# Down product of a sparse MLP by one level of Strassen's algorithm, with its weight sums made two stages earlier, and a routed product rearranged as a pipeline over batches

## The diff under test

In the sparse MLP the down product of a pair (256 rows, 2752 hidden columns, 1024 outputs) becomes seven block products over halves (128 rows, 1376 hidden columns as 11 chunks, 512 outputs). GpSimd makes four sums of the transposed activations; VectorE and GpSimd combine the seven products. The weight ring has 7 buffers. The sums of down weights are made by GpSimd during local attention, one piece for each of its 16 batches, from pieces that are loaded and stored again. The places of the counts around the first gate, the transposes and x change too. Local attention loads its constants in another order and divides its outputs in two halves. The routed product transposes x of the next batch between the two halves of the base product of this one.

```diff
+                def load_pieces(b):
+                    if not is_first(b):
+                        sp.wait_ge(sums_stored, 16 * b)
+                    sp.dma_start(pieces[:, :, :], columns_of(w_down, b)).then_inc(pieces_full, 16)
+                def store_sums(b):
+                    sp.wait_ge(sums_made, b + 1)
+                    sp.dma_start(columns_of(w_down_sums, b), pieces[:, :, :]).then_inc(sums_stored, 16)
+                each_batch(sp, every)
...
+                def piece_sums(b):
+                    b11, b12, b21, b22 = (pieces[:, k, :] for k in range(4))
+                    pool.wait_ge(pieces_full, 16 * (b + 1))
+                    nc.gpsimd.tensor_tensor(b11, b12, b11, ALU.subtract)
+                    pool.drain()
+                    nc.gpsimd.tensor_tensor(b12, b22, b12, ALU.subtract)
+                    pool.drain()
+                    nc.gpsimd.tensor_tensor(b22, b22, b11, ALU.subtract)
+                    pool.drain()
+                    nc.gpsimd.tensor_tensor(b21, b21, b22, ALU.subtract)
+                    pool.drain().then_inc(sums_made, 1)
+                def step(b, it, p, last):
+                    if not last:
+                        pool.wait_ge(norm.var_ready[p], it + 2)
+                        norm_power(nc, norm.st[:, p, :], norm.nhalf[:, :]).then_inc(norm.rstd_ready[p], 1)
+                    piece_sums(b)
+                each_batch(pool, step)
...
                     v.wait_ge(rsum_ready, b + 1)
-                    whole = o[:, p, :, :, :].rearrange("p i e q -> p (i e q)")
-                    nc.vector.tensor_tensor(whole, whole, rsum[:, p, :, :].rearrange("p i n -> p (i n)"), ALU.mult)
-                    v.drain().then_inc(o_ready, 1)
+                    for h in range(2):
+                        part = o[:, p, 8 * h:8 * (h + 1), :, :].rearrange("p i e q -> p (i e q)")
+                        nc.vector.tensor_tensor(part, part, rsum[:, p, 2 * h:2 * h + 2, :].rearrange("p i n -> p (i n)"),
+                                                ALU.mult).then_inc(o_ready, 1)
...
-DOWN = [(c, 0, D) for c in range(20)] + [(c, h * BANK, BANK) for c in (20, 21) for h in range(2)]
-RING = 8
+HALF_I = I // 2
+CHUNKS = [(c, min(P, HALF_I - c)) for c in range(0, HALF_I, P)]
+NCH = len(CHUNKS)
+H11, H12, H21, H22, HS3 = range(5)
+D1, D7, D2, D4, D5, D6, D3 = range(7)
+DOWN_PRODUCTS = [(H11, ("block", 0)), (HS3, ("sum", 1)), (H12, ("block", 2)), (H22, ("sum", 2)), (H21, ("sum", 0)),
+                 (H11, ("sum", 3)), (H12, ("block", 3))]
+DOWN_BANK = [0, 1, 2, 3, 0, 1, 2]
+SUMS_READY = {D7: 1, D5: 2, D6: 3, D3: 4}
+PER_PRODUCT = (NCH + 1) // 2
+DOWN = [(k, c, min(2, NCH - c)) for k in range(len(DOWN_PRODUCTS)) for c in range(0, NCH, 2)]
+Y_TAKES = 6
+RING = 7
 LOADS = 2 * LOADS_W + len(DOWN)
 assert LOADS % RING == 0
 T_U2, T_11, T_U3, T_22, T_V, T_21, T_12 = range(1, 8)
 NT = 7
 TAKEN_AT = {P6: T_U2, P7: T_U3, P5: T_V, P2: T_11, P4: T_21, P3: T_12}
 assert NP * STEPS % 4 == 0
-TURNS = [(g, p) for g in range(6) for p in range(2)]
+GROUPS_H = [(k, g) for k in range(2) for g in range(0, NCH, 4)]
+TURNS = [(g, p) for g in GROUPS_H for p in range(2)]
+assert len(TURNS) == 12
 EARLY = 8
 TURN_IN_UP = {1: (0, 1), 2: (2, 3), 3: (4, 5, 6, 7)}
-TURN_AT_DOWN = 5
-X_AT_DOWN = 13
+TURN_AT_DOWN = D1
+X_AT_DOWN = D2
+SECOND_TURNED = 2
+COUNTS_FIRST = 3
 COUNTS_EARLY = 28
 COUNTS_BEHIND_FIRST = 17
 COUNTS_IN_UP = 3
+COUNTS_BEFORE_TURNS = 2
+COUNTS_BEFORE_X = 3
...
-        first_up = sT[:, :, :, :].rearrange("p a c t -> p a (c t)")
+        first_up = sT[:, 0:4, :, :].rearrange("p (a k) c t -> p a (k c t)", a=2)
+        y1, yV, yU = (u[:, :, :].rearrange("p a n -> p (a n)")[:, 0:BANK] for u in (u1, u2, u3))
...
+                def h_sums(j, late):
+                    if not late:
+                        pool.wait_ge(sT_ready, len(TURNS) * j + 6)
+                        nc.gpsimd.tensor_tensor(sT[:, HS3, :, :], sT[:, H11, :, :], sT[:, H21, :, :], ALU.subtract
+                                                ).then_inc(hs_ready, 1)
+                        return
+                    pool.drain()
+                    pool.wait_ge(sT_ready, len(TURNS) * (j + 1))
+                    nc.gpsimd.tensor_tensor(sT[:, H21, :, :], sT[:, H21, :, :], sT[:, H22, :, :], ALU.add).then_inc(hs_ready, 1)
+                    pool.drain()
+                    pool.wait_ge(down_read, READS * j + PER_PRODUCT * (D1 + 1))
+                    nc.gpsimd.tensor_tensor(sT[:, H11, :, :], sT[:, H21, :, :], sT[:, H11, :, :], ALU.subtract).then_inc(hs_ready, 1)
+                    pool.drain()
+                    pool.wait_ge(down_read, READS * j + PER_PRODUCT * (D2 + 1))
+                    nc.gpsimd.tensor_tensor(sT[:, H12, :, :], sT[:, H12, :, :], sT[:, H11, :, :], ALU.subtract).then_inc(hs_ready, 1)
+                def y_add(j):
+                    for taken, p, i, part in ((2, 0, 0, y1), (5, 1, 0, yU), (5, 1, 1, yU), (6, 0, 1, yV)):
+                        out = xr[:, p, i * BANK:(i + 1) * BANK]
+                        pool.wait_ge(y_taken, Y_TAKES * j + taken)
+                        nc.gpsimd.tensor_tensor(out, out, part, ALU.add).then_inc(y_added, 1)
+                        pool.drain().then_inc(y_ready[p], 1)
...
                     if not is_first(j):
                         for q in range(STEPS):
                             weigh(j, half, q)
+                    h_sums(j, False)
                     if left == 2:
                         norm.pool(pool, j + 2)
+                    h_sums(j, True)
+                    if left == 2:
                         x_sums(j + 2, half)
+                    y_add(j)
...
-                def add(j):
-                    for i in range(2):
-                        for p in range(2):
-                            if i == 0:
-                                v.wait_ge(x_tile[p].full, x_tile[p].turn(j))
-                            v.wait_ge(y_full, 4 * j + (2 * i + p + 1))
-                            part = xr[:, p, i * BANK:(i + 1) * BANK]
-                            nc.vector.tensor_tensor(part, part, PS[:, 2 * p + i, :], ALU.add).then_inc(y_taken, 1)
-                    v.drain()
-                    for p in range(2):
-                        v.nop().then_inc(y_ready[p], 1)
+                def product_of(j, k):
+                    v.wait_ge(down_read, READS * j + PER_PRODUCT * (k + 1))
+                    return PS[:, DOWN_BANK[k], :]
+                def y_add(j, k, p, i):
+                    if i == 0:
+                        v.wait_ge(x_tile[p].full, x_tile[p].turn(j))
+                    out = xr[:, p, i * BANK:(i + 1) * BANK]
+                    return nc.vector.tensor_tensor(out, out, product_of(j, k), ALU.add)
+                def y_first_two(j):
+                    v.wait_ge(h_ready, 4 * STEPS * (j + 1))
+                    v.wait_ge(y_first, j + 1)
+                    nc.vector.tensor_tensor(yU, y1, product_of(j, D7), ALU.add).then_inc(y_taken, 1)
+                def y_fifth(j):
+                    y_add(j, D5, 1, 1)
+                    nc.vector.tensor_tensor(yV, y1, product_of(j, D5), ALU.add).then_inc(y_taken, 1)
+                def y_sixth(j):
+                    v.drain()
+                    nc.vector.tensor_tensor(yU, yU, product_of(j, D6), ALU.add)
+                    nc.vector.tensor_tensor(yV, yV, product_of(j, D6), ALU.add).then_inc(y_taken, 1)
+                nc.vector.memset(sT[CHUNKS[-1][1]:P, :, NCH - 1, :], 0.0)
...
                     if first:
+                        some(COUNTS_FIRST)
                         for q in range(STEPS):
                             gate_step(1, 1, q, lambda at: some(1))
                         for q in range(STEPS):
                             first_up_step(q, lambda at: some(1))
                     elif second:
+                        v.wait_ge(y_added, 4 * j)
                         for q in range(STEPS):
                             gate_step(j + 1, 1 - half, q, lambda at: some(1))
                     elif left:
                         some(1)
+                        v.wait_ge(y_added, 4 * j)
                         gate_step(j + 1, 1 - half, 0, lambda at: some(1))
                         some(COUNTS)
                         threshold()
                         apply = [lambda: sizes(half, 0), lambda: keep(half, 0), lambda: sizes(half, 1), lambda: keep(half, 1)]
                         gate_step(j + 1, 1 - half, 1, lambda at: apply.pop(0)())
...
                             norm.apply_one(v, j + 2, p)
+                    some_next(1)
+                    y_first_two(j)
+                    some_next(2)
+                    y_add(j, D2, 0, 0).then_inc(y_taken, 1)
+                    some_next(2)
+                    y_add(j, D4, 1, 0).then_inc(y_taken, 1)
+                    some_next(3)
+                    y_fifth(j)
+                    some_next(2)
+                    y_sixth(j)
                     some_next(COUNTS)
```

(197 more changed lines are left out.)

287 lines of the change are left out of this document (125 added, 162 removed).

## The program it belongs to

```python
x = x + _L0_attn_ref(_layernorm(x), ...)       # self attention
x = x + _L0_xattn_ref(_layernorm(x), ctx, ...) # local attention, window of 16 columns
x = x + _L0_ffn_ref(_layernorm(x), ...)        # low-rank mixture
x = x + _L1_attn_ref(_layernorm(x), ...)       # sparse MLP, below
x = x + _L1_xattn_ref(_layernorm(x), ctx, ctx) # autocorrelation
x = x + _L1_ffn_ref(_layernorm(x), ...)        # routed product, below

def _L1_attn_ref(x, w_gate, w_up, w_down):     # I = 2752 hidden columns
    s = silu(einsum('bsh,ih->bsi', x, w_gate))
    k = int(0.5 * I)
    _, idx = top_k(-abs(s), k)                 # the k smallest of each row
    s = s with those set to 0
    s = s * einsum('bsh,ih->bsi', x, w_up)
    return einsum('bsi,hi->bsh', s, w_down)

def _L1_ffn_ref(x, W_base, b_base, W_router, b_router, lora_A, lora_B):
    base_out = einsum('bsd,od->bso', x, W_base) + b_base
    logits = einsum('bsd,ed->bse', x, W_router) + b_router
    weights = sparsemax(logits)
    h = einsum('bsd,edr->bser', x, lora_A)
    return base_out + einsum('bser,bse,ero->bso', h, weights, lora_B)
```

## Baseline

| | |
|---|---|
| time, median of 3 runs (lowest to highest) | 4615.58 us (4611.54 to 4619.35) |
| the profiled execution, its time and its span | 4636.07 us, 4633.9 us |
| TensorE matmuls busy | 4190.0 us, 90% of the span |
| VectorE, ScalarE, GpSimd busy | 2764.8 us (60%), 1842.1 us (40%), 498.7 us (11%) |
| local attention | about 783 to 1430 us |
| sparse MLP | about 1965 to 3819 us |
| routed product | about 4276 to 4634 us |
| all cores' mean granted TensorE clock | 0.961 |

### Its profile

How to read it: one execution, slowest core, us unless ns; L and a number is a source line. 1 busy time by engine, 2 the same in 40 slices (tenths; PEclk the granted TensorE clock), 3 DMA queues, 4 the chain that set the end, 5 groups by cost and what they waited for, 6 DMA issues and landing times. The chain is left out here.

```text
span 4633.9 us, 60126 instructions
## 1 busy us (share of the span) xinstructions
PE 4190.0 (90%) x19346; PEld 2357.5 (51%) x19346; DVE 2764.8 (60%) x6191; ACT 1842.1 (40%) x3523; POOL 498.7 (11%) x434
## 2 busy tenths in 40 slices
PE   8999997988896999698679999999999897997998
PEld 4555553666563555365345556565656443443444
DVE  4454544666665444248688687868687706886222
ACT  3343433555552111026466464646465503332000
POOL 0000000000002455410001010101101000000111
PEclk9999998999997999899889999999999998999999
DMA  3010101111113333587266869696968544443211
GB/s 133 28 41 27 41 23 45 52 56 56 53 41 112 119 152 152 207 294 243 93 212 225 275 206 305 196 305 203 300 202 290 178 166 130 152 138 122 106 68 68
DMA packets 167932, 673.39 MB, mean 145 GB/s; under 512 B 19857, under 2 KB 21778, under 8 KB 165650
## 3 DMA queue, kind: packets, MB, share of 16 engines
q1 hardware_dynamic: 167698, 670.36, 42.5%
HBM read 572.24 MB, written 72.88 MB: 139 GB/s over the span
## 5 line engine op out<-in xcount | busy, mean ns | idle before, releaser
L2266 PE MATMUL g_ps<-g_ring,g_xT 128*128 128x344 f32 x3584 | 1060.8, 458 | 72.1 <-ACT g_u L2153 19.6
L2266 PEld LDWEIGHTS g_ps<-g_ring,g_xT 128*128 128x128 f32 x3584 | 685.2, 192 | 439.4 <-issue 34.4
L2337 PE MATMUL g_ps<-g_ring,g_sT 128*128 128x512 f32 (+1 forms) x1408 | 610.7, 593 | 2.8 <-ACTq L2184 1.8
L2171 ACT ACTIVATE g_spare_act<-g_high,g_small 128x1504 bf16<-128x1504 uint16 x256 | 394.3, 1541 | 252.3 <-DVE g_small L1965 194.8
L2171 ACT ACTIVATE g_spare_act<-g_low,g_small 128x1504 bf16<-128x1504 uint16 x256 | 394.2, 1541 | 127.0 <-DVE g_small L1965 116.6
L2337 PEld LDWEIGHTS g_ps<-g_ring,g_sT 128*128 128x128 f32 (+1 forms) x1408 | 265.0, 190 | 336.3 <-issue 330.6
L1938 DVE TENSOR_SCALAR_CACHE_REDUCE g_spare<-g_low,g_small 128x1248 uint16<-128x1248 uint16 x256 | 376.8, 1509 | 15.6 <-issue 5.7
L1938 DVE TENSOR_SCALAR_CACHE_REDUCE g_spare<-g_high,g_small 128x1248 uint16<-128x1248 uint16 x256 | 376.4, 1508 | 2.5
L593 PE MATMUL a_ps<-a_wqkv,a_xT 128*128 128x512 f32 x768 | 338.1, 594 | 0.0
L1997 DVE TENSOR_TENSOR g_u<-g_u,g_ps 128x344 f32<-128x344 f32 x276 | 138.4, 510 | 218.1 <-PE g_ps L2266 196.0
L529 ACT ACTIVATE a_probs<-a_ps,a_nmax 128x128 f32<-128x128 f32 x512 | 181.3, 366 | 215.8 <-DVE a_nmax L438 207.6
(11 more groups left out here) (271 smaller groups left out, 5639.6 us busy)
## 6 DMA issues: line engine op xcount, KB each, us to landing
g_ring<-w_sums SPq DMA_DIRECT2D x256, 688.0 KB, 5.1
g_ring<-in_w_gu SPq DMA_DIRECT2D x192, 688.0 KB, 5.2
g_ring<-in_w_down SPq DMA_DIRECT2D x160, 512.0 KB, 3.7
m_blocks<-in_w_gu SPq DMA_DIRECT2D x16, 1376.0 KB, 8.4
w_sums<-m_blocks SPq DMA_DIRECT2D x32, 688.0 KB, 3.7
c_vf<-c_vf SPq DMA_DIRECT2D x64, 256.0 KB, 3.8
a_xn<-in_x SPq DMA_DIRECT2D x16, 512.0 KB, 4.0
a_xr<-in_x SPq DMA_DIRECT2D x16, 512.0 KB, 3.5
```

What stands on the lines that cost most here:

```text
L2171: nc.scalar.activation(spare_act[:, p, :], keys[:, p, DVE_COLS:I], ACT.Sign, scale=-1.0, bias=trial[:, p:p + 1], accum_out=signs[:, p:p + 1])
L2266: last = nc.tensor.matmul(PS[:, bank, 0:WIDE], xT[:, half, a, c, :], ring[:, slot, c * WIDE:(c + 1) * WIDE], start=(c == 0), stop=(c == HC ...
L2337: last = nc.tensor.matmul(PS[:, 2 * p + own, :], sT[0:q, p, c, :], ring[0:q, slot, h * BANK:(h + 1) * BANK], start=(c == 0), stop=(c == le ...
```

## Forecast, written ahead of the run

The prediction took TensorE to bound the sparse MLP. Its terms, -15 us for that stage, -32 us for the routed product and -6 us for local attention, made -53 us: about 4562 us, between 4495 and 4604 us.

## Timing with the edit

Run time stayed within half a per cent, down by 0.34%.

| | median | lowest to highest |
|---|---|---|
| kernel before | 4620.07 us | 4610.84 to 4639.81 (12 runs) |
| changed kernel | 4604.96 us | 4601.38 to 4619.2 (12 runs) |

The ratio is 0.9966, with a 95% interval of 0.995 to 0.9982: faster by about 15 us. The forecast was 4562 us, and the result lies above its range of 4495 to 4604 us.

What follows compares the result with a forecast made beforehand.

Steps and rivals of the forecast that it cites:

- some 1.2 us: Next gate's start: without the loop turn's 4.23 us, ScalarE's first copy would come about 1.2 us before TensorE's four banks fill.
- That the saving would be given back in a wait behind the counts: Sparse MLP: most of the 76 us saved is lost in a new wait of some 10 us at each gate's start.
- That the chain would keep its length but for 2 us: Count chain beside the down product: seven VectorE additions add 4.8 us, earlier transposes of x spare some 3 us.
- way to a slower kernel: Additions and GpSimd's sums lengthen the chain 12 us a pair instead of 2, six times; 4630 us; chance of slower 0.04.
- That a middle pair would move by 0 to +2 us: Sparse MLP, middle pairs: each moves by 0 to +2 us despite the shorter down product, +5 us in all.
- That only 76 us of TensorE's work would go: Down product: 77 matmuls instead of 88 a pair, 9.5 us less, 76 us in eight pairs.
- The ends of the stage: Sparse MLP: last pair keeps 8 us, three counts ahead of the second gate give 12 us; -15 us for the stage.
- That the routed product would give 32 us: Routed product: loses most of three waits, 29.6 us together, and with an earlier first transpose gains about 32 us.
- That local attention would start 6 us sooner: Local attention: may start 6 us sooner, with GpSimd's sums there running beside idle time.

## Afterwards

### Why the prediction was wrong, step by step

**The main cause.** The changed kernel is 15 us faster than the one before: the routed product gives 43 us, and the sparse MLP, in which the seven-product scheme saves TensorE 77 us of matmuls, takes 27 us more (1880.5 against 1853.5 us). Five middle pairs lost 56.0 us, the last pair but one 8.2 us; the first two pairs won 12.8 and 15.0 us, the last 9.4 us. The middle pairs lost because a gate cannot pass its first four banks until ScalarE has done the 29th count of a threshold search that VectorE carries. That chain ended only 0.8 us before TensorE needed it in the pair looked at (the forecast had some 1.2 us), and it got 11.3 us longer while TensorE's down product got 9.3 us shorter: 11.3 + 9.3 - 0.8 = 19.8 us, and TensorE waits 19.88 us at the gate of that pair, 18.0 to 20.3 us at the five. The greater part of the 11.3 us, 9.7 us, is VectorE held up by GpSimd's four new sums; with these sums over one column the kernel took 45 us less.

**That the saving would be given back in a wait behind the counts: right.** The forecast named the wait, its place and its cause, but put it at 10 us and not 20. With 11 counts at half width the changed kernel took 4526.36 us and the kernel before 4587.45 us, 61 us apart in place of 15. In the middle pairs it was not the buffer that the gate shares with GpSimd's additions: in the pair that was looked at, GpSimd's last addition ended at 2780.60 us, ScalarE's count at 2781.62 us, and the copy began at 2781.86 us; in the other four that addition ended 1.0 to 3.1 us before the count. Behind the first down product and behind the last but one it was that buffer: the copy began 0.03 and 0.08 us after GpSimd's last addition, 2.8 us after ScalarE's last count.

**That the chain would keep its length but for 2 us: wrong, and this is the step that failed.** The forecast took seven additions of VectorE, 4.8 us, less 3 us for the earlier transposes, and put GpSimd's four new sums of the transposed activations at nothing, without a reason. It had them only in its way to a slower kernel, 12 us a pair instead of 2, and that was nearly the measured size. While GpSimd adds two f32 tiles of 1408 columns, some of VectorE's instructions do not end before GpSimd's does. GpSimd's second sum and VectorE's instruction beside it:

```profile
2699.02 3.15 POOL L1988 TENSOR_TENSOR g_sT<-g_sT 128x1408 f32<-128x1408 f32 x1 [2.50 <-ACTq L2316]
```

```profile
2699.21 2.97 DVE L2067 TENSOR_TENSOR g_small<-g_small 128x2 f32<-128x2 f32 x1
```

An addition of 2 columns, 0.16 us long elsewhere, lasted 2.97 us, until 0.01 us after GpSimd's end. Four such places cost 9.7 us in that pair. The additions cost seven times 0.6 us, 4.2 us. On balance 2.6 us came back elsewhere, which makes 11.3 us: VectorE's wait of 5.03 us for ScalarE behind the transposes of x is gone, but GpSimd's four sums of x, which both kernels make, now hold up three of VectorE's small instructions by 2.2 us in all, and held up one by 0.7 us before. With GpSimd's sums over one column each the kernel took 4560.2 us, 45 us less than the changed one; without the additions instead 4584.96 us, 20 us less; without either 4528.13 us, 77 us less.

This is what the Trainium skill states in "SBUF — State Buffer", section "Who interferes with whom": VectorE and GpSimd share a port pair, whichever instruction has it keeps it to its end, and the other is blocked in full. The trace agrees, also in that it goes both ways: GpSimd's fourth sum, which met a VectorE instruction already under way, took 4.07 us where the others took 3.15 to 3.17 us. The Trainium skill's "GPSIMD Engine Reference", section "8. Key points", puts the contention at VectorE's instructions in a 2-port perf mode or with two SBUF inputs. The trace agrees in that not every instruction of VectorE is met: of the 512 counts, each with one uint16 input, the 134 that ran beside an addition of GpSimd took 1507 ns on average and the others 1509 ns, and the few additions from PSUM that did so took 0.69 us like the rest.

**That a middle pair would move by 0 to +2 us: wrong through that step.** It moved from 214.48 to 226.57 us, 12.1 us. Beside the longer chain a wait brings its own loss: the first 48 matmul records behind it took 15.77 us in another middle pair of the changed kernel and 15.56 us behind the one wait of before, where 320 in a row, in the kernel before with shortened counts, took 92.80 us, or 13.9 us for 48. In the 37 us around such a wait TensorE, idle for 19.9 us of them, had a granted clock of 0.72 on average, between its levels of 1.2 and 2.4 GHz; in the same stretch of the kernel before, with no wait, it was 1.00, the level of 2.4 GHz.

**That only 76 us of TensorE's work would go: right.** The down product fell by 77 us, its share of a pair from 79.8 to 70.5 us. No wait of over 1.1 us for weights is left in the stage, though the down stage moved 300 GB/s with seven buffers: the traffic is not what ate the gain.

**The ends of the stage: right, but for one pair left out.** Three counts in the wait ahead of the second gate were to give 12 us, and the first pair got 12.8 us shorter. The last pair was to give 8 us and gave 9.4 us. Neither was tried alone. The second stretch, from the first down product to the second, was not reckoned and gave 15.0 us; how much of that is the shorter down product and how much the new places of the transposes and counts was not tried. Nor was the last pair but one reckoned, which has all 32 counts of the next threshold in its chain and lost 8.2 us: there the wait at the start of the last up product rose from 2.4 to 29.4 us. The trace of the changed kernel shows two reasons beside GpSimd's sums and VectorE's additions. This pair has no normalisation of x in its chain, so VectorE came to its first addition before TensorE had the product and waited 7.82 us; and at the end ScalarE's copy waited 2.83 us for GpSimd's last addition:

```profile
3609.89 0.69 DVE L2167 TENSOR_TENSOR g_u<-g_u,g_ps 128x512 f32<-128x512 f32 x1 [7.82 <-PE g_ps L2481]
```

```profile
3695.15 0.46 ACT L2290 ACTIVATE g_u<-g_ps 128x344 f32<-128x344 f32 x1 [2.83 <-POOL g_xr L2000]
```

With the sums and the additions both over one column TensorE still waited 22.7 us here, and VectorE 9.02 us for its product. Moving that addition was not tried.

**That the routed product would give 32 us: right in kind, 11 us short.** By the trace it gave 42.8 us (347.0 to 304.2 us), and put alone into the kernel before it gave about 39 us by the medians. The three waits, 29.6 us, are gone. TensorE's busy time fell as well, from 310.4 to 296.3 us for the same 976 instructions: where groups follow without a break, the next begins 0.16 us before the last one's recorded end, so each of the 62 breaks removed (63 before, one after) saves that too, about 10 of the 14 us.

**That local attention would start 6 us sooner: not borne out.** The wait for GpSimd's constants stayed (13.8 us before, 15.2 us after), and the sparse MLP's first instruction stands between 1939.7 and 1957.1 us with the new local attention, between 1941.1 and 1964.7 us with the old one. No gain and no cost of the weight sums can be told apart there.

Put into the forecast's sum, the measured terms account for the result: 56 us in place of 5 for the five middle pairs and 8 us for the last but one put 59 us onto 4562 us; the second stretch (15 us) and the routed product (11 us) take 26 us off, and local attention's 6 us come back: about 4601 us. These terms are read from the traces afterwards; the sum shows that nothing large is missing. That the result lies only 1 us outside the forecast's range is luck: the 26 us that were not reckoned hid almost half of the 59.

### What to carry to other kernels

Before work is given to an idle GpSimd, look at what VectorE does at that time: if VectorE carries a chain, an instruction of GpSimd can cost that chain up to its full length. Here it did so beside VectorE's instructions with two SBUF operands and beside its f32 instructions with one (1.36 us for 0.17 us), and not beside the uint16 counts. Before TensorE's work is cut, look for the chain that runs beside it, and take its slack at the next meeting point: here it was 0.8 us (the copy began 87.97 us after down's start, TensorE can go on 0.5 us after that, and it had its four banks full at 79.8 + 9.52 us) against a saving of 9.3 us. Such a saving is worth having only once the chain is shortened or moved; with GpSimd's new sums and VectorE's new additions both over one column it was still worth only 1.9 us a pair. And where a step is put into a chain behind a fixed number of counts, look at the pair with the least other work in that chain: there the step may come too early and wait, as it did for 7.82 us in the last pair but one.

### What the runs showed of the hardware

- An instruction of VectorE over 2 columns can last until the GpSimd addition beside it ends: 2.97 and 1.36 us in place of 0.17 us. Over the stage VectorE's two-input step of 2752 columns took 3987 ns on average with GpSimd's sums and 3079 ns without them, its normalisation of 1024 columns 1158 and 810 ns:

```profile
L2078 DVE SCALAR_TENSOR_TENSOR g_low<-g_high,g_small,g_s 128x2752 uint16<-128x2752 uint16 x16 | 63.1, 3987 | 0.0
...
L95 DVE TENSOR_SCALAR g_xn<-g_xn,g_st 128x1024 f32<-128x1024 f32 x16 | 18.0, 1158 | 1.5 <-POOL g_st L100 0.9
```

These are the groups of VectorE in the sparse MLP of the changed kernel.

- One wait of TensorE of 10.4 to 10.9 us in the low-rank mixture, in code that no kernel here changed, stands in three of the eight traces and not in the others, with the old kernel and with the new one. Why is not known. A single trace of each kernel would have put it to the change.
